# The first head pair's score bounds by token group, and its last quarter of projections as filler, in a transformer layer

## What was changed

The plan gives the first pair a bound per group of 512 queries: a running maximum of the norms of the groups so far, which is enough for causal attention. The first two groups' bounds are made in the front (`norm_first`, `rows_first`, `spread_first` on TensorE, their parts on VectorE and ScalarE between tiles), those of the last two as filler. The last quarter's queries, keys and V of the first pair become filler of the first steps, and LEAD goes from 40 units to 8. The second quarter of Wv is loaded at step 6 and not at the end of the front, the later ones at steps 37 and 55 (24 and 46 before); SyncE has the first loads of quantized pieces at step 6 of its program (1 before), the first dequantization comes after step 8 (3 before), and the g2 row's place goes from unit 44 to unit 60. The buffer `sqb` lies elsewhere. Some limits on the rotary steps of later pairs change as well.

```diff
-LEAD = 40.0
+LEAD = 8.0
...
     def front_late(self):
-        late = []
-        self.front = []
-        for t in range(NT + 2):
-            tg, k = divmod(t - 5, 4)
-            if 0 <= tg < 3:
-                if k < 2:
-                    late.append((t + 2, "raw", k, tg))
-                else:
-                    late.append((t + 2, "v", 2 * tg + k - 2, 0))
-                if k == 3:
-                    late.append((t + 3, "square", tg, 0))
-                    if tg < 2:
-                        late.append((t + (3 if tg > 0 else 5), "rope", tg, 0))
-            self.front.append([x[1:] for x in late if x[0] == t + 1])
-        n = NT + 2
-        while any(x[0] > n for x in late):
-            n += 1
-            self.front.append([x[1:] for x in late if x[0] == n])
+        self.front = [[] for t in range(NT + 3)]
+        for tg in range(3):
+            t = 4 * tg + 6
+            self.front[t].append(("raw", 0, tg))
+            self.front[t + 1].append(("raw", 1, tg))
+            self.front[t + 2].append(("v", 2 * tg, 0))
+            self.front[t + 2].append(("square", tg, 0))
+            self.front[t + 3].append(("v", 2 * tg + 1, 0))
+        for tg in range(2):
+            t = 4 * tg + 8
+            self.front[t + 1].append(("norm", tg, 0))
+            self.front[t + 2].append(("rows", tg, 0))
+            self.front[t + 3].append(("run", tg, 0))
+            self.front[t + 4].append(("stb", tg, 0))
+            self.front[t + 5].append(("negub", tg, 0))
+            self.front[t + 5].append(("rope", tg, 0))
     def make_order(self):
-        blocks = [("v", 1, range(0, 4)), ("q", 1, None), ("q", 2, None), ("v", 1, range(4, 6)),
+        blocks = [("t", 0, 3), ("v", 0, range(6, 8)), ("q", 1, None), ("v", 1, range(0, 4)), ("q", 2, None), ("v", 1, range(4, 6)),
                   ("q", 3, None), ("v", 1, range(6, 8)), ("q", 4, None), ("v", 2, range(0, 6)),
                   ("q", 5, None), ("v", 2, range(6, 8)), ("q", 6, None),
-                  ("v", 3, range(0, 6)), ("t", 0, None), ("t", 1, None),
-                  ("t", 2, None), ("v", 3, range(6, 8)), ("t", 3, None)]
-        extra = [(0.0, 1.0, ("norm", 0, 0)), (4.0, 1.0, ("norm", 0, 1)), (9.0, 0.2, ("rows", 0)),
-                 (20.0, 0.1, ("spread", 0)), (44.0, 0.1, ("g2",))]
+                  ("v", 3, range(0, 6)), ("t", 7, 0), ("t", 7, 1),
+                  ("t", 7, 2), ("v", 3, range(6, 8)), ("t", 7, 3)]
+        extra = [(1.0, 0.5, ("norm0", 2)), (10.0, 0.1, ("rows0", 2)), (25.0, 0.1, ("spread0", 2)),
+                 (60.0, 0.1, ("g2",))]
         units = []
         at = 0.0
         for what, m, part in blocks:
             if what == "q":
-                extra += [(at + 42, 1.0, ("norm", m, 0)), (at + 70, 1.0, ("norm", m, 1)),
-                          (at + 76, 0.2, ("rows", m)), (at + 91, 0.1, ("spread", m))]
+                extra += [(at + 42, 1.0, ("norm", m, 0)), (at + (68 if m in (1, 2, 5) else 70), 1.0, ("norm", m, 1)),
+                          (at + (73 if m in (1, 2, 5) else 76), 0.2, ("rows", m)), (at + (83 if m in (1, 2, 5) else 91), 0.1, ("spread", m))]
                 units += [(1.0, ("q", m, j, tg, fc)) for j in range(2) for tg in range(4) for fc in range(NCH)]
                 at += 64
             elif what == "t":
-                extra += [(at + 22, 0.5, ("norm7", m)), (at + 31, 0.1, ("rows7", m)), (at + 46, 0.1, ("spread7", m))]
-                units += [(1.0, ("q", NP - 1, j, m, fc)) for j in range(2) for fc in range(NCH)]
+                extra += [(at + 22, 0.5, (f"norm{m}", part)), (at + 31, 0.1, (f"rows{m}", part)),
+                          (at + 46, 0.1, (f"spread{m}", part))]
+                units += [(1.0, ("q", m, j, part, fc)) for j in range(2) for fc in range(NCH)]
...
-        return 1.15 * w if m == 0 else w
+        return 1.25 * w if m == 0 else w
...
+                if m == 0:
+                    if j == 1:
+                        self.due[s + 6].append(("rope0", tg, 0))
...
+        self.due[1].append(("rope0", 2, 0))
         fill_to(LEAD, -1)
         done = 0
         run = 0.0
         for s in range(ns):
-            if s > 3 and done < N_ATT and (self.quiet(s) == s or (N_ATT * (s + 1)) // (ns - 13) > done + 3):
+            if s > 8 and done < N_ATT and (self.quiet(s) == s or (N_ATT * (s + 1)) // (ns - 13) > done + 3):
...
-    sqb = at("sqb", S, BF16, RF)
+    sqb = at("sqb", S, BF16, RG)
...
-                if s == 1:
+                if s == 6:
...
-            load_wv(1)
             load_wqk(1)
-            exchange0(0, 3)
-            exchange0(1, 3)
             for s in range(-1, ns):
-                if s in (3, 24, 46):
+                if s in (6, 10, 37, 55):
                     w.wait_ge(s_sc, 2 * s)
-                    if s == 3:
-                        w.wait_ge(s_qk0, 8)
+                    if s == 10:
+                        w.wait_ge(s_use, use("q", 0, 1, 3))
                         load_wqk(2)
                     else:
-                        load_wv(2 if s == 24 else 3)
+                        load_wv({6: 1, 37: 2, 55: 3}[s])
                 for piece in plan.fill[s]:
                     if piece[0] != "q" or piece[4] < NCH - 1:
                         continue
                     _, m, j, tg, _ = piece
-                    if m == NP - 1:
+                    if m == 0:
+                        w.wait_ge(s_evac, use("q", 0, j, tg))
+                        exchange(j, 512 * tg, 512 * (tg + 1), d_swp0[tg])
...
+                if m == 0 and qg < 2:
+                    w.wait_ge(s_fneg, qg + 1)
+                elif m == 0:
+                    w.wait_ge(s_evac, use("spread0", qg))
+                else:
+                    w.wait_ge(s_evac, use("spread7", qg) if m == NP - 1 else use("spread", m))
+                bias = negub0[:, qg:qg + 1] if m == 0 else negub7[:, qg:qg + 1] if m == NP - 1 else negub[:, m:m + 1]
...
+            def bound_product(pair):
+
+                e.tensor_scalar(nm2[0:1, 2:3], pair[:, 0:1], pair[:, 1:2], 1e-18, ALU.mult, ALU.max).then_inc(s_bprod, 1)
+
+            def bound_negative(r):
+
+                w.at(e.tensor_scalar(stb[0:1, 0:1], nm2[0:1, 2:3], 1.0, -1.0, ALU.add, ALU.mult),
+                     s_bexp, r + 1).then_inc(s_stb, 1)
+
+            def norm0(tg):
+                w.at(e.reduce_max(nm0[0:64, tg:tg + 1], ps[tg][0:64, 512:1024], axis=AX.X), s_fn, tg + 1).then_inc(s_fnout, 1)
+
+            def run_first(tg):
+                w.at(e.reduce_max(run0[0:1, 0:2] if tg == 0 else run0[0:1, 2:4],
+                                  ps[tg][0:1, 512:576].rearrange("p (a b) -> p a b", b=32), axis=AX.X),
+                     s_fr, tg + 1).then_inc(s_run0, 1)
+                w.wait_ge(s_run0, tg + 1)
+                if tg > 0:
+                    e.tensor_max(run0[0:1, 0:2], run0[0:1, 0:2], run0[0:1, 2:4]).then_inc(s_run0, 1)
+                    w.wait_ge(s_run0, tg + 2)
+                bound_product(run0[0:1, 0:2])
+
+            def negub_first(tg):
+                w.at(e.tensor_copy(negub0[:, tg:tg + 1], ps[tg][:, 576:577]), s_fsp, tg + 1).then_inc(s_fneg, 1)
...
+                if m == 0:
+                    w.at(e.tensor_mul((sq, sqb)[j][:, lo:hi], raw[j][:, lo:hi], raw[j][:, lo:hi]), s_evac, n).then_inc(s_sq0, 1)
+                    return
...
+            def norm0_out(tg):
+                b = plan.bank["norm0", tg]
+                w.at(e.reduce_max(nm0[0:64, tg:tg + 1], ps[3][0:64, 512 * b:512 * (b + 1)], axis=AX.X),
+                     s_use, use("norm0", tg)).then_inc(s_evac, 1)
+
+            def rows0_out(tg):
+                n = use("rows0", tg)
+                b = plan.bank["rows0", tg]
+                w.at(e.reduce_max(run0[0:1, 2:4], ps[3][0:1, 512 * b:512 * b + 64].rearrange("p (a b) -> p a b", b=32),
+                                  axis=AX.X), s_use, n).then_inc(s_evac, 1)
+                w.wait_ge(s_evac, n)
+                e.tensor_max(run0[0:1, 0:2], run0[0:1, 0:2], run0[0:1, 2:4]).then_inc(s_run0, 1)
+                w.wait_ge(s_run0, tg + 2)
+                bound(tg, run0[0:1, 0:2])
...
+            def norm_first(tg):
+                w.wait_ge(s_sq0, 2 * tg + 2)
+                w.wait_ge(s_set, 2)
+                for j in range(2):
+                    last = e.matmul(ps[tg][32 * j:32 * (j + 1), 512:1024], hsel[:], (sq, sqb)[j][:, 512 * tg:512 * (tg + 1)],
+                                    start=True, stop=True, tile_position=(0, 32 * j), skip_group_check=True)
+                last.then_inc(s_fn, 1)
+
+            def rows_first(tg):
+                w.wait_ge(s_fnout, tg + 1)
+                w.wait_ge(d_idf, 16)
+                e.transpose(ps[tg][0:1, 512:576], nm0[0:64, tg:tg + 1], idn_f[0:64, 0:64]).then_inc(s_fr, 1)
+
+            def spread_first(tg):
+                w.wait_ge(s_stb, tg + 1)
+                e.matmul(ps[tg][:, 576:577], ones_row[0:1, :], stb[0:1, 0:1], start=True, stop=True).then_inc(s_fsp, 1)
+
```

(17 more changed lines are left out.)

## What the kernel has to compute

```python
xn = layernorm(x)                                   # x: (8, 2048, 1024), no gain or shift here
q, k, v = xn @ Wq, xn @ Wk, xn @ Wv                 # 16 heads of 64
q, k = rope(q), rope(k)
attn = softmax(causal(q @ k.T / 8))
s = (attn @ v) @ Wo
h = layernorm(xn) * ln_gamma + ln_beta              # eps 1e-5
w1 = (fc1_q - 128) * fc1_scales                     # (1024, 4096), int32, scales per 128 rows
w2 = (fc2_q - 128) * fc2_scales                     # (4096, 1024)
z = silu(h @ w1 + fc1_bias) @ w2 + fc2_bias
out = x + s * silu(xn + 0.5 * z)
```

## The kernel as it stood

| what | before |
|---|---|
| time, median of 3 runs | 963.59 us (961.79 to 964.02) |
| the profiled execution's own time | 961.11 us |
| its span, slowest core | 959.6 us (cores: 951.1 to 959.6) |
| TensorE busy (matmuls) | 885.0 us, 92% |
| VectorE busy | 440.7 us, 46% |
| ScalarE busy | 460.8 us, 48% |
| granted TensorE clock, mean of the slowest core | 0.985 |
| TensorE busy from 120 to 200, 200 to 300, 300 to 400 us | 73.26, 94.27, 94.27 us |
| ScalarE busy in the same stretches | 64.67, 85.25, 83.80 us |
| TensorE busy from 84 to 96 and from 96 to 120 us | 11.79 and 19.32 us |
| granted clock from 96 to 120 us | 0.86 |

### Its profile

The page is one execution under the profiler, slowest core; times in us unless marked ns, Lnnn a source line. Parts: engine busy times, 40 slices in busy tenths (PEclk is TensorE's granted clock), DMA queues, the critical chain, the costliest instruction groups (busy, mean ns, idle before and its releaser), DMA issues.

```text
span 959.6 us, 15484 instructions; the slowest of 8 cores (951.1 to 959.6 us)
## 1 busy us (share of the span) xinstructions
PE 885.0 (92%) x6494; PEld 449.1 (47%) x6494; DVE 440.7 (46%) x753; ACT 460.8 (48%) x582; POOL 74.5 (8%) x154
## 2 busy tenths in 40 slices
PE   1679889999999999977999999999999999999997
PEld 1455345455645564534444444444444444444443
DVE  3665577686757676766222221110143333433333
ACT  4974578788888887887333333334100000000000
POOL 1141021011001003200000000000000000000000
PEclk9999899999999999978999999999999999999999
DMA  9644868677657857422798888975754533542210
GB/s 234 178 83 71 253 177 196 223 201 228 200 167 178 281 159 248 149 84 71 248 286 266 258 249 244 271 197 168 219 140 137 143 106 114 159 119 73 77 55 33
DMA packets 89669, 166.65 MB, mean 174 GB/s; under 512 B 8048, under 2 KB 44672, under 8 KB 89472
## 3 DMA queue, kind: packets, MB, share of 16 engines
q1 hardware_dynamic: 77200, 148.30, 50.3%
q0 software_dynamic: 12400, 17.38, 10.1%
HBM read 130.57 MB, written 35.66 MB: 173 GB/s over the span
## 4 chain that ended last, share of the span: by engine, by line
PE 74%; ACT 10%; DVE 9%; DMA 6%; issue 2%; SPq 0%; POOL 0%; DVEq 0%; POOLq 0%
PE ps L1211 23%; PE ps L1249 23%; ACT pb L660 7%; PE ps L1040 6%; PE ps L1228 6%; PE ps L1146 5%; PE ps L999 4%; PE ps L1165 4%; DMA dqs<-fc_scales 3%; DMA xbuf<-x 2%; DVE raw L770 1%; DMA swp<-raw 1%; PE ps L994 1%; DVE dqo L760 1%; ACT xnb L610 1%
## 5 line engine op out<-in xcount | busy, mean ns | idle before, releaser
L660 ACT ACTIVATE pb<-ps,negub 128x1024 bf16<-128x1024 f32 (+1 forms) x320 | 295.2, 983 | 67.8 <-PE ps L1146 65.4
L1211 PE MATMUL ps<-xn,w1t 128*128 128x512 bf16 x1024 | 223.8, 379 | 0.0
L680 ACT ACTIVATE yst<-ps,b 128x512 bf16<-128x512 f32 x128 | 88.0, 687 | 140.4 <-PE ps L1211 140.4
L1211 PEld LDWEIGHTS ps<-xn,w1t 128*128 128x128 bf16 x1024 | 99.5, 98 | 116.8
L686 ACT ACTIVATE tf<-tf 128x512 f32<-128x512 f32 x32 | 20.1, 629 | 257.8 <-DVE tf L969 257.8
L1040 PE MATMUL ps<-xn,wqk 128*128 128x512 bf16 x448 | 119.7, 386 | 1.2 <-DVE nm L794 0.7
L1249 PE MATMUL ps<-w2a,ybuf 128*128 128x512 bf16 x512 | 115.7, 379 | 0.0
L1146 PE MATMUL ps<-qk,qk 64*128 64x512 bf16 (+3 forms) x640 | 102.6, 364 | 12.1 <-ACT pb L660 9.6
L1249 PE MATMUL ps<-w2b,ybuf 128*128 128x512 bf16 x500 | 113.1, 379 | 0.0
L1165 PE MATMUL ps<-v_tm,pb 128*128 128x65 bf16 x2176 | 98.2, 195 | 14.4 <-DVE pb L889 7.1
L1165 PEld LDWEIGHTS ps<-v_tm,pb 128*128 128x128 bf16 x2176 | 89.2, 99 | 47.4 <-issue 17.6
(11 more groups left out here) (101 smaller groups left out, 550.6 us busy)
## 6 DMA issues: line engine op xcount, KB each, us to landing
dqi<-fc_q SPq DMA_DIRECT2D x64, 512.0 KB, 6.7
dqs<-fc_scales SPq DMA_DIRECT2D x64, 512.0 KB, 8.0
y_spill<-yst SPq DMA_DIRECT2D x32, 512.0 KB, 4.3
ybuf<-y_spill SPq DMA_DIRECT2D x7, 2048.0 KB, 12.3
w_deq<-dqo SPq DMA_DIRECT2D x40, 256.0 KB, 5.9
xbuf<-x SPq DMA_DIRECT2D x16, 512.0 KB, 6.3
w1t<-w_deq SPq DMA_DIRECT2D x32, 256.0 KB, 5.6
xt<-x SPq DMA_DIRECT2D x16, 512.0 KB, 4.0
```

Of the source, the lines that this page charges most:

```text
L660: w.at(e.activation(fap(pbuf[n_done % 6], [[512, 2], [1, n]], offset=off), fap(ps[i], [[512, 2], [1, n]], offset=off), AF.Exp, bias=bias, ...
L680: w.at(e.activation(yst[f % 3][:, 512 * tg:512 * (tg + 1)], ring[n % 4], AF.Silu, bias=b1[:, f:f + 1]), s_fc1, n + 1).then_inc(s_silu, 1)
L1211: last = e.matmul(ring[n % 4], w1t[f % 4][:, 128 * fc:128 * (fc + 1)], xn[:, S * fc + 512 * tg:S * fc + 512 * (tg + 1)], start=(fc == 0), ...
```

## A guess before measuring

Behind the last tile TensorE was taken to bound the kernel, ScalarE's exponentials close behind. 963.6 - 7.2 (stall) - 3 (filler) + 1 (front) = 954.4; predicted 954.5 us, 8 times in 10 between 946 and 962.

## On the chip

The edit hardly moved the run time (-0.3%).

| what | after | before |
|---|---|---|
| time, median | 960.38 us | 963.46 us (of the runs taken beside it) |
| ratio, 95% interval | 0.997 (0.996 to 0.9981) | |
| the profiled execution's own time | 958.82 us | 961.11 us |
| its span, slowest core | 957.3 us (cores: 953.3 to 957.3) | 959.6 us (951.1 to 959.6) |
| mean of the eight cores' spans | 955.3 us | 956.1 us |

The change brought 3.1 us (1.8 to 3.9 by the interval) where 9 were forecast.

A forecast was written before the change was run, and what follows sets the result against it.

The forecast's parts named there:

- the first stall: Near 100 us TensorE waits 4.7 us behind VectorE's first dequantization, then runs at low clock; both should go: 7.2 us.
- About 1 us for the bounds in the front: In the front, the bounds' two short chains through three engines were to cost about 1 us.
- 3 us from more filler, which covers waits for exponentials: In the attention steps, some 0.37 more units per step cover a third of 9.6 us of scores' waits: 3 us.
- The strongest way to the other side: Short first steps: VectorE delivers masks late, TensorE pays two stalls, 14 us against 10 saved: about 968 us; slower 0.10.

## Review

### Why the direction was right and the size was not

The step of the forecast that failed is the largest term of its sum: 7.2 us were to come back with the first stall, where TensorE stood behind VectorE and VectorE behind the late first loads of quantized pieces. Removing that stall alone brought 2.1 us in the mean of the cores. And the sum put at nothing what the loads, at their new time, do to other transfers: 5.2 us.

The main cause: the change removed one stall of TensorE behind a transfer and made another. Its rule that the first dequantization comes after step 8 lets the plan catch up at steps 9, 10 and 11; the three loads of 1 MB that follow fill the DMA engines from 102 to 120 us, the transfers that swap halves of the next pair's key rows for the rotary product (the exchange) take up to 8.3 us on the slowest core, VectorE stands at step 17 for them, and TensorE behind VectorE. With the pieces put back at steps 4, 8, 11 and 18 and all else changed, the kernel took 957.0 us, 0.9939 of the kernel before where the change stands at 0.997; with six loads cut to 8 rows and every compute instruction in place, 953.4, 0.9911.

- **The first stall goes: right; 7.2 us for it: wrong.** The forecast took TensorE's 4.7 us and an estimated 2.5 us of slow clock from the slowest core's trace. On the other seven cores the same wait was 0.9 to 3.6 us, 2.3 in the mean of all, and the program ends with whichever core is slowest then. With the loads put early in the kernel before and nothing else, the mean end of the cores moved from 956.1 to 954.0, 2.1 us, and a milder wait of VectorE for an exchange near 110 us, 0.7 to 3.1 us on seven cores, went with it; the time's ratio, 0.9995 (0.9964 to 1.0025), doesn't tell it from nothing.
- **About 1 us for the bounds in the front: 2.6.** For each of two groups they are five or six short operations of VectorE and two of ScalarE. On the slowest core these take 2.9 and 0.9 us, the two maxima of the norms 0.67 each, and most of them stand ahead of the next tile's statistics and normalization, on a chain from tile to tile without slack. Without them, at a constant bound, the last tile's transposition came back from 68.4 to 65.7 us, and two executions took 956.6 and 957.0 us, beside 961.7 for the kernel before.
- **3 us from more filler, which covers waits for exponentials: right on its own row, and not all.** That wait fell from 9.6 to 6.8 us on the slowest core, 2.8. In steps 20 to 80 the changed kernel does 22 more filler matmuls in the same 133.6 us, at 0.22 us each 4.8 us; TensorE's idle time fell by 3.0 us there, and the rest is not located. And from the last tile to step 0 it takes 4.3 us in place of 20.2, with 63.7 fewer matmuls ahead of it, 1.9 us more than these account for. Together up to 6.7 us. This part was not run alone; it is an estimate from the traces.
- **Not foreseen: the new stall.** The forecast followed the loads only to their own dequantization, and never asked what else would be in the queues when they ran. Steps 12 to 20 lost 3.9 us to it, since they took 24.8 us, and 20.9 with the pieces at their old steps (0.9 us of this went back in steps 0 to 12, which took that much longer then). Steps 100 to 120 show the same pattern, dequantizations at 104, 105 and 108; with the loads behind these cut they took 45.9 in place of 47.2, 1.3 us.
- **The strongest way to the other side** was that VectorE, with more work among the short first steps, delivers masks late, and that TensorE pays two stalls for it, 14 us. VectorE did hold TensorE up, but standing idle for a transfer: 3.7 us of its own, 2.7 of TensorE's on the slowest core.

The sum in means of the cores: -2.1 for the first stall, +2.6 for the front, +3.9 and +1.3 for the two new stalls, -6.7 for the filler give -1.0; measured is 956.1 to 955.3, -0.8. That it comes so close is in part luck: beyond what their units account for, steps 80 to 100 lost 0.8 us, steps 100 to 120 another 0.7 and steps 120 to 147 gained 1.5, and none of this is in the sum. The time moved more than the mean, 3.1 us, and the slowest core of the traces moved 2.3 (959.6 to 957.3). Why is not shown. The stall removed had been unequal, 0.9 us on one core and 4.7 on another, but with this stall alone removed the slowest core lay as far above the mean as before it (4.0 and 3.8 us in the median of the executions).

The plan's shift also left three steps where there were five between the last key projection of the second pair and its rotary product. That makes a late exchange felt sooner. It was not run alone; with three steps kept and the loads thinned the wait went, so three steps are enough when these loads are out of the queues.

The exchange is issued by GpSimd and the loads by SyncE, and still one delays the other: 7.2 us in the median from issue to landing beside the loads, 2.8 without. The Trainium skill, "DMA: Bandwidth & Descriptors", section "Queues, rings and completion order", says that each DMA engine takes turns between the queue rows it has work for, packet by packet. The trace fits this as far as it goes: the loads on SyncE's queue slow a transfer on GpSimd's by these 4.4 us; the turns themselves no run here shows. Nor does a run tell how much of the delay came by way of the exchange's own queue: loads of projection weights that GpSimd had issued at 101 us, ahead of the exchange, took up to 13.6 us and were still under way when it was issued at 111.4, and with the six loads cut they took at most 8.3.

### What to carry to other kernels

When loads are moved, list what else the DMA queues carry at the new time, above all small transfers that an in-order engine waits for: spreading a burst of three 1 MB loads over earlier steps was worth 3.0 us by the ratios, as much as the whole change. Price a stall on all cores before it goes into a sum; that of the slowest core is lost only as far as no other core is close behind. On a chain without slack from tile to tile, add up every short operation put ahead of it: 2.6 us here for two bounds, forecast at 1.

### What was not expected of the hardware

A transfer of 128 KB that took 2.2 to 3.6 us with three loads of 1 MB cut to 8 rows took 6.6 to 8.3 us beside these loads, which stand on another queue (slowest core of each run). After 2.7 us in which TensorE stood nearly idle (0.41 us busy in the 3 us from 120), its granted clock was 0.61 over the next 3 us, that is partly at the lower of its two levels, 1.2 GHz, and sixteen value matmuls took 1.08 us in place of 0.66; so a stall costs more than its length, and 24.8 us against 20.9 for the eight steps holds both.
